# A two-layer fp32 perceiver on one core: output folds copied once and doubled by DMA, loads and key turns in another order, and a first key unit of 16 tiles

### Which function is being tuned?

```python
x = x + _L0_xattn_ref(_layernorm(x), ctx_512, ...)   # a: 16 heads, causal, so 64 keys matter
x = x + _L0_attn_ref(_layernorm(x), ...)             # b: gated projection, softmax(-dt) over 512 columns
x = x + _L0_ffn_ref(_layernorm(x), ...)              # c: 8 experts of 256, router, low rank parts on 2
x = x + _L1_xattn_ref(_layernorm(x), ctx_512, ...)   # d: 16 heads over all 6272 keys
x = x + _L1_attn_ref(_layernorm(x), ...)             # e: 32 heads of 8, causal
x = x + _L1_ffn_ref(_layernorm(x), ...)              # f: 8 of 32 experts of 96

def _L1_xattn_ref(hidden_q, kv_c, Wq, w_kc_q, w_kc_kv, W_qr, W_kr, Wo):      # H=16, K=128, D_C=64
    q_hk = (hidden_q @ Wq.T).reshape(Bv, Sv, H, K)
    q_big = _apply_rope(jnp.einsum('bshk,hkq->bshq', q_hk, w_kc_q), ...)
    kv_r = _apply_rope(kv_c, ...)
    q_r = jnp.einsum('bshq,hqr->bhsr', q_big, W_qr)
    k_r = jnp.einsum('bld,hdr->bhlr', kv_r, W_kr)
    attn = jax.nn.softmax(jnp.einsum('bhsr,bhlr->bhsl', q_r, k_r), axis=-1)
    ctx_c = jnp.einsum('bhsl,bld->bhsd', attn, kv_r)
    ctx_lat = jnp.einsum('bhsd,hkd->bhsk', ctx_c, w_kc_kv)
    return ctx_lat.transpose(0, 2, 1, 3).reshape(Bv, Sv, H * K) @ Wo.T
```

### What does the change do?

Layer b's small tensors (`dt`, columns, temperature) are loaded ahead of the context and rope tables, and `b_win` and `b_wout` behind the weights of `fold_keys`; the weights of `fold_output` come ahead of those of the queries. `fold_keys(0)` runs ahead of layer b. The expert layer transposes its first two pairs between its gate matmuls, and VectorE copies one pair back. The output folds are copied once, into one half of the partitions, and two DMAs from SBUF to SBUF fill the other half later; two folds run before layer d's norm ends, one between the queries and one behind the maxima. Key groups 9 to 12 are turned and split between the first maxima. The first group's units have 16 and 33 tiles, so that there are 16 first maxima and not 20, and 36 second ones and not 32. Counts of matmuls without use change with it.

```diff
...
 C_SUM_BANK = 6
+MID_BANK, MID_AT = (2, 2, 3, 4), (0, 256, 0, 0)
 QK_BANK = (5, 3, 4, 5)
...
 Q_BANK = (2, 4)
-FOLD_BANK = (4, 6, 1, 2)
-FOLD_OPS = 4
+FOLD_BANK = (4, 3, 6, 4)
+FOLD_OPS = 2
 ROPE_TILES = (slice(0, 25), slice(25, 49))
...
 UNIT_GROUP = (0, 0, 1)
-UNIT_FIRST = (0, 20, 0)
-UNIT_TILES = (20, 29, 49)
-UNIT_BASE = (0, 20, 49, 98)
+UNIT_FIRST = (0, 16, 0)
+UNIT_TILES = (16, 33, 49)
+UNIT_BASE = (0, 16, 49, 98)
 UNITS = 3
-SLICE = (512, 464, 484)
-MAX_BASE = (0, 20, 52, 104)
+SLICE = (512, 470, 484)
+MAX_BASE = (0, 16, 52, 104)
 ACC_BANK = (0, 4, 0)
...
-    return (t in (7, 14), t in (5, 12, 19, 25), t % 3 != 1 or t > 38)[u]
+    return (t in (5, 11), t in (5, 12, 19, 26), t % 3 != 1 or t > 38)[u]
...
-W = dict(start=9, xT=3, a_xT=2, a_softmax=8, a_probs=2, a_o=2, a_oT=2, b_norm=16, b_gate=1, c_norm=2,
-         max=0, q_high=5, d_norm=5, max_row=1, e_norm=16, e_xT=2, e_softmax=14, e_probs=1, e_o=2, e_oT=2, f_norm=11)
+W = dict(start=9, xT=3, a_xT=2, a_softmax=8, a_probs=2, a_o=2, a_oT=2, a_out=4, b_norm=6, b_gate=1, c_norm=2,
+         max=0, q_high=2, d_norm=5, max_row=1, e_norm=16, e_xT=2, e_softmax=14, e_probs=1, e_o=2, e_oT=2, f_norm=11)
...
 LOADS = dict(x=1, cst=1, actx=1, awkv=1, awq=1, awo=1, b=3, bw=2, cgu_first=1, lora=3, cgu=1, cdown=1, ctx0=1, ctx1=1,
-             rope0=1, rope1=1, wr=2, wo=2, wq=1, kcq=1, fwr=1, ebias=2, ew=2, fgu=2, fgu_late=1, fdown=6)
+             rope0=1, rope1=1, wr=2, wo=2, wo_twice=2, wq=1, kcq=1, fwr=1, ebias=2, ew=2, fgu=2, fgu_late=1, fdown=6)
 GU_EARLY = 5
...
             load("awkv", a_wkv[:, :], dram["a_wkv"])
+            load("b", dt_row[:, :], dram["dt"].partition_broadcast(P))
+            load("b", columns, dram["columns"])
+            load("b", temp, dram["temp"].partition_broadcast(P))
             for part, at_t in enumerate(ROPE_TILES):
...
                     load("awo", a_wo[:, :, :], dram["a_wo"])
-            load("b", dt_row[:, :], dram["dt"].partition_broadcast(P))
-            load("b", columns, dram["columns"])
-            load("b", temp, dram["temp"].partition_broadcast(P))
+            load("wr", x_wqr[:, :, :], dram["x_wqr"])
+            load("wr", x_wkr[:, :, :], dram["x_wkr"])
             load("bw", b_win[:, :, :], dram["b_win"])
             load("bw", b_wout[:, :, :], dram["b_wout"])
-            load("wr", x_wqr[:, :, :], dram["x_wqr"])
-            load("wr", x_wkr[:, :, :], dram["x_wkr"])
...
             load("cdown", l0_down[:, :, :, :], dram["c_down"])
+            load("wo", x_kckv[:, :, :], dram["x_kckv"])
+            load("wo", x_wo[:, :, :], dram["x_wo"])
             load("wq", x_wq[:, :, :], dram["x_wq"])
             load("kcq", x_kcq[:, :, :], dram["x_kcq"])
-            load("wo", x_kckv[:, :, :], dram["x_kckv"])
-            load("wo", x_wo[:, :, :], dram["x_wo"])
...
+            sp.wait_ge(ev("wo_fold"), X_H // 4 * FOLD_OPS)
+            folded = x_wo[:, :, :].rearrange("p (n e) d -> p n e d", e=2)
+            for e in range(2):
+                load("wo_twice", folded[(1 - e) * L:(2 - e) * L, :, e, :], folded[e * L:e * L + L, :, e, :])
...
+            def keys_folded(n):
+                act.wait_ge(ev("qk_fold_psum"), n + 1)
+                act.activation(x_qk[:, n // 2, 8 * (n % 2):8 * (n % 2) + 8, :],
+                               bank(QK_BANK[n], rows=slice(0, X_HALF)).rearrange("p (h d) -> p h d", h=8),
+                               ACT.Copy).then_inc(ev("qk_fold"), 1)
+            keys_folded(0)
...
                 act.activation(b_sig[:, hs, :], b_clip[:, hs, :], ACT.Sigmoid).then_inc(ev("b_sigmoid"), 1)
-            for n in range(4):
-                act.wait_ge(ev("qk_fold_psum"), n + 1)
-                act.activation(x_qk[:, n // 2, 8 * (n % 2):8 * (n % 2) + 8, :],
-                               bank(QK_BANK[n], rows=slice(0, X_HALF)).rearrange("p (h d) -> p h d", h=8),
-                               ACT.Copy).then_inc(ev("qk_fold"), 1)
+            for n in range(1, 4):
+                keys_folded(n)
...
                 act.activation(c_mid[:, j, :], bank(2 + j, C_F), ACT.Silu).then_inc(ev("c_silu"), 1)
+                if j == 2:
+                    act.wait_ge(ev("c_midT_psum"), 1)
+                    act.activation(c_midT[:, 0:2, :, :], bank(MID_BANK[0]).rearrange("p (j f q) -> p j f q", j=2, f=2),
+                                   ACT.Copy).then_inc(ev("c_midT"), 1)
             def keys_high(n):
...
                     src = bank(FOLD_BANK[n], rows=slice(e * L, e * L + L)).rearrange("p (c d) -> p c d", c=2)
-                    for half in range(2):
-                        act.activation(heads[half * L:half * L + L, :, e, :], src, ACT.Copy).then_inc(ev("wo_fold"), 1)
+                    act.activation(heads[e * L:e * L + L, :, e, :], src, ACT.Copy).then_inc(ev("wo_fold"), 1)
...
-            def mid_turned(n):
-                act.wait_ge(ev("c_midT_psum"), n + 1)
-                act.activation(c_midT[:, 2 * n:2 * n + 2, :, :],
-                               bank(2 + n).rearrange("p (j f q) -> p j f q", j=2, f=2),
-                               ACT.Copy).then_inc(ev("c_midT"), 1)
-            mid_turned(0)
-            keys_high(0)
-            mid_turned(1)
+            act.wait_ge(ev("c_midT_psum"), 2)
+            act.activation(c_midT[:, 2, :, :], bank(MID_BANK[2], 2 * P, MID_AT[2]).rearrange("p (f q) -> p f q", f=2),
+                           ACT.Copy).then_inc(ev("c_midT"), 1)
             act.wait_ge(ev("lora_m_psum"), 1)
             act.activation(lora_m[:, :], bank(7, S), ACT.Copy).then_inc(ev("lora_m"), 1)
-            keys_high(1)
-            keys_twice(0)
-            keys_twice(1)
-            for n in range(2, 5):
+            for n in range(KGROUPS):
                 keys_high(n)
                 keys_twice(n)
+                if n in (1, 2):
+                    output_weights(n - 1)
+                if n == 2:
+                    queries_back(0)
                 if n == 3:
-                    queries_back(0)
-            keys_high(5)
-            queries_back(1)
-            keys_twice(5)
-            keys_high(6)
-            keys_twice(6)
-            output_weights(0)
-            keys_high(7)
-            keys_twice(7)
-            output_weights(1)
-            for n in range(8, KGROUPS):
-                keys_high(n)
-                keys_twice(n)
-                if n == 8:
+                    queries_back(1)
+                if n == 5:
+                    output_weights(2)
+                if n == 6:
                     queries_high(0)
...
             queries_back(2)
-            output_weights(2)
             act.wait_ge(ev("qwide_psum"), 1)
...
                                ACT.Copy).then_inc(ev("q_wide"), 1)
-            output_weights(3)
             act.preload_act_table(ACT.Exp)
...
                     exp_scores(u, t)
+                    if u == 0 and t == 2:
+                        output_weights(3)
                     if u == 0 and t == 2 * QUERIES_STEP + 2:
...
                                          ALU.mult, ALU.mult).then_inc(ev("c_mid"), 1)
+            dve.wait_ge(ev("c_midT_psum"), 2)
+            dve.tensor_copy(c_midT[:, 3, :, :], bank(MID_BANK[3], 2 * P, MID_AT[3]).rearrange(
+                "p (f q) -> p f q", f=2)).then_inc(ev("c_midT_dve"), 1)
             rope_sum(1, 0)
...
-            norm("d", res[:, :], nrm[:, :], lambda: keys_low(2))
+            norm("d", res[:, :], nrm[:, :], lambda: keys_low(1))
+            turned_twice("d", 5)
+            keys_low(2)
             keys_low(3)
-            turned_twice("d", 5)
+            rotate(0)
             keys_low(4)
-            rotate(0)
+            rotate(1)
             keys_low(5)
             keys_low(6)
-            rotate(1)
-            keys_low(7)
-            keys_low(8)
             dve.wait_ge(ev("q_high"), 1)
...
             queries_low(0, q_lm0[0:L, :])
-            for n in range(9, KGROUPS):
-                keys_low(n)
+            keys_low(7)
+            keys_low(8)
...
                 maximum(0, m)
+                if m < GH and m % 2:
+                    keys_low(9 + m // 2)
             largest(0)
...
+            keep_warm(W["a_out"], 0)
+            fold_keys(0)
             keep_warm(W["b_norm"], 0)
...
+            def turn_c(n):
+                for j in range(2 * n, 2 * n + 2):
+                    pe.wait_ge(ev("c_mid"), j + 1)
+                    for f in range(2):
+                        ins = pe.transpose(bank(MID_BANK[j], P, MID_AT[j] + f * P), c_mid[:, j, f * P:(f + 1) * P], ident)
+                ins.then_inc(ev("c_midT_psum"), 1)
...
                 ins.then_inc(ev("c_gu"), 1)
+                if j == 2:
+                    turn_c(0)
...
-            def turn_c(n):
-                pe.wait_ge(ev("c_mid"), 2 * n + 2)
-                for j in range(2 * n, 2 * n + 2):
-                    for f in range(2):
-                        ins = pe.transpose(bank(2 + n, P, (j % 2) * 2 * P + f * P), c_mid[:, j, f * P:(f + 1) * P],
```

(81 more changed lines are left out.)

### Where does the old version spend its time?

The page is one execution under the profiler, slowest core; times in us unless marked ns, Lnnn a source line. Parts: engine busy times, 40 slices in busy tenths (PEclk is TensorE's granted clock), DMA queues, the critical chain, the costliest instruction groups (busy, mean ns, idle before and its releaser), DMA issues.

```text
span 287.5 us, 3870 instructions
## 1 busy us (share of the span) xinstructions
PE 266.9 (93%) x1445; PEld 153.4 (53%) x1445; DVE 171.3 (60%) x361; ACT 106.5 (37%) x198; POOL 88.1 (31%) x77
## 2 busy tenths in 40 slices
PE   8999999798768979999999999999999999999995
PEld 2448635596547755654456654365544435535442
DVE  2649574532347866586688988454574575573542
ACT  2232345323951562444333443452525540020410
POOL 1450000000000096386977778442514200000000
PEclk9999999955859977999999999999999999999999
DMA  6999999600000000008999000000000007000000
GB/s 193 390 369 409 430 423 431 258 0 1 0 2 0 0 2 0 1 0 278 399 259 220 8 0 0 0 3 0 0 1 2 0 0 284 19 0 0 2 0 9
DMA packets 7089, 31.59 MB, mean 110 GB/s; under 512 B 1184, under 2 KB 1632, under 8 KB 5664
## 3 DMA queue, kind: packets, MB, share of 16 engines
q1 hardware_dynamic: 7072, 31.36, 30.2%
HBM read 31.29 MB, written 0.07 MB: 109 GB/s over the span
## 4 chain that ended last, share of the span: by engine, by line
PE 75%; DVE 13%; ACT 4%; DMA 3%; SPq 2%; issue 1%; POOL 0%; DVEq 0%
PE ps L1474 17%; PE ps L1442 8%; PE ps L1460 8%; DVE key_max L980 6%; PE ps L1466 6%; PE ps L1140 4%; PE ps L1612 4%; DMA vec<-temp 3%; PE ps L1288 2%; SPq L369 2%; PE ps L1371 2%; PE ps L1630 2%; PE ps L1495 2%; PE ps L1380 2%; PE ps L1207 2%; ACT x_wo L585 2%
## 5 line engine op out<-in xcount | busy, mean ns | idle before, releaser
L476 POOL TENSOR_TENSOR den_pool<-den_pool,probs 128x512 f32<-128x512 f32 x53 | 68.8, 1298 | 47.7 <-ACT probs L659 43.5
L659 ACT ACTIVATE probs<-ps 128x512 f32<-128x512 f32 x98 | 54.2, 600 | 76.3 <-PE ps L1466 71.0
L980 DVE TENSOR_REDUCE key_max<-ps 128x1 f32<-128x484 f32 (+2 forms) x104 | 61.2, 650 | 19.3 <-PE ps L1442 19.1
L1474 PE MATMUL ps<-probs,kv 128*64 128x512 f32 x196 | 49.3, 611 | 0.9 <-ACT probs L659 0.9
L1442 PE MATMUL ps<-keys,q_hh 128*128 128x484 f32 (+2 forms) x104 | 41.5, 443 | 3.4 <-DVE key_max L980 3.2
L1460 PE MATMUL ps<-q_hh,keys 128*128 128x512 f32 x98 | 40.7, 420 | 0.2 <-ACT probs L659 0.2
L1466 PE MATMUL ps<-q_lm,keys 66*128 66x512 f32 x98 | 39.5, 406 | 0.0
L997 DVE TENSOR_TENSOR ps<-ps,probs 128x512 f32<-128x512 f32 x34 | 23.8, 700 | 21.0 <-ACT probs L659 19.0
L1140 PE MATMUL ps<-warm_data 128*128 128x512 bf16 x114 | 31.5, 411 | 1.1 <-DVE warm_data L824 1.1
L1442 PEld LDWEIGHTS ps<-keys,q_hh 128*128 128x128 f32 x104 | 20.2, 202 | 18.6 <-DVE key_max L980 15.1
L1460 PEld LDWEIGHTS ps<-q_hh,keys 128*128 128x128 f32 x98 | 18.6, 190 | 18.8 <-issue 13.0
(11 more groups left out here) (240 smaller groups left out, 314.0 us busy)
## 6 DMA issues: line engine op xcount, KB each, us to landing
l_gu<-c_gu SPq DMA_DIRECT2D x2, 2048.0 KB, 16.5
l_gu<-f_gu SPq DMA_DIRECT2D x1, 3072.0 KB, 11.8
l_gu<-f_gu SPq DMA_DIRECT2D x1, 2112.0 KB, 7.9
l_down<-c_down SPq DMA_DIRECT2D x1, 2048.0 KB, 23.1
x_wq<-x_wq SPq DMA_DIRECT2D x1, 2048.0 KB, 26.2
x_wo<-x_wo SPq DMA_DIRECT2D x1, 2048.0 KB, 30.3
x_kcq<-x_kcq SPq DMA_DIRECT2D x1, 1536.0 KB, 29.4
l_down<-f_down SPq DMA_DIRECT2D x2, 768.0 KB, 16.8
```

The costliest lines, as they stand in the source:

```text
L476: pool.tensor_tensor(acc, acc, probs[:, (UNIT_BASE[u] + t) % PROBS, :], ALU.add).then_inc(ev(done), 1)
L659: act.activation(probs[:, n % PROBS, :], bank(SCORE_BANK[n % 3], GQ), ACT.Exp).then_inc(ev("probs"), 1)
L980: dve.tensor_reduce(key_max[:, UNIT_GROUP[u], j, k:k + 1], bank(MAX_BANK[n % 3], b - a), AX, ALU.max).then_inc(ev("key_max"), 1)
L1474: pe.matmul(bank(ACC_BANK[u], GQ, rows=slice((t % 2) * L, (t % 2) * L + L)), kv[:, UNIT_FIRST[u] + t, 0:L], probs[:, (UNIT_BASE[u] + t) % ...
```

### What were the times without the change?

| | us |
|---|---|
| median of three runs | 289.16 |
| lowest, highest run | 287.71, 290.94 |
| profiled execution, its own time | 289.6 |
| its span in the trace | 287.5 |
| TensorE, VectorE, ScalarE, GpSimd busy | 266.9, 171.3, 106.5, 88.1 |

### What happened to the run time?

Change in run time: -5.3%.

| | before, us | after, us |
|---|---|---|
| median (lowest to highest) | 288.86 (287.71 to 290.94), 4 runs | 274.56 (272.38 to 281.51), 4 runs |
| median of runs at a granted clock of 0.970 or more | 282.13 (281.35 to 284.11), 8 of 20 later runs | 274.05 (272.38 to 275.07), 3 of the 4 runs |
| median of runs at 0.964 or less | 288.03 (286.71 to 290.4), 12 of 20 later runs | 281.51, 1 of the 4 runs |
| span of the profiled execution | 287.5 | 272.3 |
| mean granted clock in it | 0.947 | 0.987 |

The ratio is 0.947, with an interval of 0.938 to 0.956. One thing has to be known to read these numbers: both kernels have two times, which go with two mean granted clocks, and the four runs before (by their times) and the profile of before are of the lower one, so that at a like clock the change is worth 8.1 us and not 14.3.

The account below looks back on a forecast made before the run. The prediction took a chain across engines to bound the kernel: front 1 us lost, expert layer 1 back, middle 11 gained (3 of it clock), attention 1 gained and 1 lost, total about 11 us, giving 278.5 us, range 272 to 286.

### What carries over to other kernels?

When a stretch runs at a low granted clock, look at what TensorE did ahead of it, and move real work that is due later into that idle; matmuls without use are for what is left, and must not stand in front of the instruction that the chain waits for. Work whose steps hop between engines belongs between steps of a stretch that another engine paces, where only its own busy time counts, not in a row ahead of it, where its waits count too. A profile is one execution: compare its mean granted clock with those of the other runs before a stage's length is taken for the program's, and compare two kernels at a like clock.

### What was not expected of the hardware?

The same idle can cost the clock in one execution and not in the next. In the kernel before, TensorE idled 0.90 and 0.93 us around the norm's transpose and the clock was 0.54 from 56 to 60 us; with the folds copied once these gaps were the same, and the clock stayed at 1.00 until past the first maximum. TensorE's timeline, with the idle ahead of each and what ended it, and the stretch from 56 to 60 us with the clock third from the end, in the kernel before and then in that second kernel:

```profile
53.96 0.33 PE L1150 MATMUL ps<-cst,nrm 64*128 64x64 f32 x2 [0.90 <-DVE nrm L705]
55.22 2.68 PE L1371 MATMUL ps<-xT,x_wq 128*128 128x64 f32 x16 [0.93 <-DVE xT L749]
56.00:60.00 4.00, 4.00 (x25) 3.80 (x25) 0.58 (x1) 1.56 (x3) 0.00 (x0) 0.54 0.03 8
54.78 0.33 PE L1154 MATMUL ps<-cst,nrm 64*128 64x64 f32 x2 [0.90 <-DVE nrm L709]
56.04 1.97 PE L1375 MATMUL ps<-xT,x_wq 128*128 128x64 f32 x16 [0.93 <-DVE xT L753]
56.00:60.00 4.00, 3.83 (x37) 3.62 (x37) 0.69 (x1) 1.60 (x3) 0.00 (x0) 1.00 0.04 11
```

The Trainium skill, in "TensorE: Matmul & The Clock Gate", Part 1, says that the monitor behind the clock runs freely and does not start anew with a kernel; that idle of one length has two outcomes here agrees with it. In the runs of the kernel before the two outcomes are some 6 us apart (medians of 282.13 and 288.03 us); no trace of it at the higher clock was kept.
